# Cross-attention and expert layer: the first shift ahead of the masks, key parts by another queue, sums judged earlier

## What was changed

In the steps ahead of the first slot, the shift and the first values step move in front of the second and third mask transposes, with other numbers of fill products. VectorE takes the first shift's parts from PSUM, and SyncE sends each part as soon as it is there. Two mask loads instead of one stand ahead of the loads of x, Wv and bv. The third part of the first head group's keys is sent by ScalarE's queue instead of GpSimd's, and counts on the semaphore of the other parts. `negblk` is made behind the first query step. At the end, VectorE judges the sums ahead of the step `b2` of the last sequence, and the verdict is multiplied and taken ahead of the last eight expert products. The last output transfer has a semaphore of its own, which is waited for in a new block behind the branch.

```diff
@@ -48,7 +48,7 @@
 DOWN_SLOTS = [57, 57, 59, 59, 61, 61, 63, 63]
 BUFFERS = 9
 WARM = 8
-FILL = {("kT", 3): 2, ("maskT", 0): 2, ("maskT", 1): 6, ("shift", 0): 4, ("maskT", 2): 8}
+FILL = {("kT", 3): 4, ("maskT", 0): 8, ("shift", 0): 2, ("v", 0): 2, ("maskT", 1): 2, ("maskT", 2): 6}
 AHEAD = 6
 EXP_LAG = 2
 
@@ -84,8 +84,8 @@
 
 
     before = [("bias", 0, 0), ("ctxT", 0, 0), ("xnT0", 0, 0), ("ctxT", 0, 1), ("q", 0, 0), ("kT", 0, 0), ("ctxT", 0, 2),
-              ("kT", 0, 1), ("ctxT", 0, 3), ("kT", 0, 2), ("kT", 0, 3), ("maskT", 0, 0), ("maskT", 0, 1), ("shift", 0, 0),
-              ("v", 0, 0), ("maskT", 0, 2)]
+              ("kT", 0, 1), ("ctxT", 0, 3), ("kT", 0, 2), ("kT", 0, 3), ("maskT", 0, 0), ("shift", 0, 0), ("v", 0, 0),
+              ("maskT", 0, 1), ("maskT", 0, 2)]
 
 
 
@@ -252,6 +252,8 @@
                 return n - len(free) if n >= len(free) else None
             return n - 1
 
+        last_out = ctx.enter_context(nc.semaphore("last_out"))
+
         def attempt(ctx, exact):
 
 
@@ -435,19 +438,25 @@
                                          ).then_inc(ks_in[hg], 16)
 
                 def place_shift(b):
-                    sp.wait_ge(shift_ready, b + 1)
+                    if b > 0:
+                        sp.wait_ge(shift_ready, PARTS + b)
                     for i in range(PARTS):
+                        if b == 0:
+                            sp.wait_ge(shift_ready, i + 1)
                         sp.dma_start(qstack[i:i + RT + 1:RT, b], shift_part[i][:, :]).then_inc(shift_in, 16)
 
                 load_ctx(0)
 
                 for i in range(NK4):
                     sp.wait_ge(ctx_in[i], 16)
-                load_mask(0, 0, 1)
+                load_mask(0, 0, 2)
+                if exact:
+
+                    sp.wait_ge(last_out, 16)
                 sp.dma_start(xs[:, TT:NT, :], x[1:B].rearrange("b (t p) d -> p (b t) d", p=P)).then_inc(x_in, 16)
                 for dst, src in ((wv[:, :], Wv), (bv_all[:, :], rows(bv, P))):
                     sp.dma_start(dst, src).then_inc(w_in, 16)
-                load_mask(0, 1, 3)
+                load_mask(0, 2, 3)
                 stack_keys(0, 0)
                 place_shift(0)
 
@@ -477,9 +486,11 @@
                         sp.wait_ge(result_ready, b)
                         sp.dma_start(out[b - 1].rearrange("(t p) d -> p t d", p=P),
                                      xs[:, (b - 1) * TT:b * TT, :]).then_inc(out_done, 16)
+                sp.wait_ge(out_done, 16 * (B - 1))
                 sp.wait_ge(result_ready, B)
-                sp.dma_start(out[B - 1].rearrange("(t p) d -> p t d", p=P), xs[:, (B - 1) * TT:, :]).then_inc(out_done, 16)
-                sp.wait_ge(out_done, 16 * B)
+                sp.dma_start(out[B - 1].rearrange("(t p) d -> p t d", p=P), xs[:, (B - 1) * TT:, :]).then_inc(last_out, 16)
+                if exact:
+                    sp.wait_ge(last_out, 16 * 2)
 
 
             @block.gpsimd
@@ -525,15 +536,6 @@
                     for kp in range(PARTS):
                         for a in range(2):
                             pool.dma_start(*query_rows(0, 1, kp, a)).then_inc(qs_in[0], 16)
-
-                def stack_last_parts():
-
-                    pool.wait_ge(ksplit_done, 1)
-                    for head in range(HG):
-                        pair, a = head // 2, head % 2
-                        row = RT * a + ROW0[PARTS - 1]
-                        pool.dma_start(kstack[row:row + HD, pair, :],
-                                       kpart[PARTS - 1][head * HD:(head + 1) * HD, :]).then_inc(k2_in, 16)
 
                 def send_rest():
 
@@ -556,7 +558,7 @@
                     if b > 0:
                         pool.wait_ge(ks_in[HG - 1], 16 * KDMAS * b)
                     if b == 1:
-                        pool.wait_ge(k2_in, 16 * HG)
+                        pool.wait_ge(ks_in[0], 16 * KDMAS)
                     link(nc.gpsimd.tensor_copy(kpart[0][:, :], kT[:, :]))
 
                     pool.wait_ge(ub_ready, b + 1)
@@ -588,7 +590,6 @@
 
 
                 send_first()
-                stack_last_parts()
                 pool.wait_ge(ve_ready, 2)
                 nc.gpsimd.tensor_tensor(rstd[:, TT:NT], var_eps[:, TT:NT], minus_half[:, TT:NT],
                                         ALU.pow).then_inc(rstd_ready, 1)
@@ -732,11 +733,10 @@
 
                 def stacked(b, hg):
 
-                    pe.wait_ge(ks_in[hg], 16 * (KDMAS * (b + 1) - (HG if hg == 0 else 0)))
+                    pe.wait_ge(ks_in[hg], 16 * KDMAS * (b + 1))
                     if hg == 0:
                         if b == 0 and not exact:
                             keep_busy(3)
-                        pe.wait_ge(k2_in, 16 * HG)
                         pe.wait_ge(ones_in, 16 * 2)
                         if b == 0 and not exact:
                             keep_busy(3)
@@ -882,9 +882,9 @@
                         for unit in first_half:
                             ffn_unit(B - 1, unit)
                 for unit in mixed[2:] + last_half:
+                    if unit == last_half[0]:
+                        misc_step(len(steps) - 1, *steps[-1])
                     ffn_unit(B - 1, unit)
-
-                misc_step(len(steps) - 1, *steps[-1])
 
 
             @block.scalar
@@ -948,6 +948,15 @@
                                                  accum_out=sumsq[:, t:t + 1]).then_inc(sq_done, 1)
                             act.wait_ge(sq_done, b * TT + t + 1)
 
+                def stack_last_parts():
+
+                    act.wait_ge(ksplit_done, 1)
+                    for head in range(HG):
+                        pair, a = head // 2, head % 2
+                        row = RT * a + ROW0[PARTS - 1]
+                        act.dma_start(kstack[row:row + HD, pair, :],
+                                       kpart[PARTS - 1][head * HD:(head + 1) * HD, :]).then_inc(ks_in[0], 16)
+
                 def exps(g):
                     k = KEYS[g % NCH]
                     act.wait_ge(masked_done, g + 1)
@@ -974,6 +983,9 @@
                     nc.scalar.activation(layer_e, layer_e, ACT.Gelu).then_inc(gelu_done, 1)
 
 
+                if exact:
+
+                    act.wait_ge(last_out, 16)
                 act.dma_start(xs[:, 0:TT, :], x[0].rearrange("(t p) d -> p t d", p=P)).then_inc(x0_in, 16)
                 act.dma_start(wq[:, :], Wq).then_inc(q_in, 16)
                 act.dma_start(bias_rows[EF:EF + 1, :], rows(bq, 1)).then_inc(bias_in, 16)
@@ -983,6 +995,8 @@
                 nc.scalar.activation(junk[:, 0:1], ident[:, 0:1], ACT.Copy)
                 for n, (kind, b, i) in enumerate(before):
                     misc_step(n, kind, b, i)
+                    if kind == "maskT" and i == 0:
+                        stack_last_parts()
                 for b in range(B):
                     for slot in range(SLOTS):
 
@@ -1115,23 +1129,34 @@
                                                 misc[0:k, 0:w * D].rearrange("p (c h d) -> p c h d", c=w, d=HD),
                                                 bvv, ALU.add).then_inc(dve_took, 1)
                     elif kind == "shift":
-                        if b > 0:
-
-                            dve.wait_ge(shift_in, 16 * PARTS * b)
+                        if b == 0:
+                            if exact:
+
+                                nc.vector.memset(shift[:, :], 0.0).then_inc(dve_took, 1)
+                                dve.wait_ge(dve_took, by_vector[n])
+                                whole = shift[:, :]
+                            else:
+                                whole = misc[0:H, 0:S]
+                            nc.vector.tensor_copy(shift_part[0][:, :], whole).then_inc(shift_ready, 1)
+                            dve.wait_ge(shift_ready, 1)
+                            last = nc.vector.tensor_tensor(shift[:, :], whole, shift_part[0][:, :], ALU.subtract)
+                            if exact:
+                                link(last)
+                            else:
+                                last.then_inc(dve_took, 1)
+                                dve.wait_ge(dve_took, by_vector[n])
+                            nc.vector.tensor_copy(shift_part[1][:, :], shift[:, :]).then_inc(shift_ready, 1)
+                            dve.wait_ge(shift_ready, 2)
+                            nc.vector.tensor_tensor(shift_part[2][:, :], shift[:, :], shift_part[1][:, :],
+                                                    ALU.subtract).then_inc(shift_ready, 1)
+                            return
+
+                        dve.wait_ge(shift_in, 16 * PARTS * b)
                         if exact:
 
                             nc.vector.memset(shift[:, :], 0.0).then_inc(dve_took, 1)
                         else:
                             nc.vector.tensor_copy(shift[:, :], misc[0:H, 0:S]).then_inc(dve_took, 1)
-                        if b > 0:
-
-                            return
-                        dve.wait_ge(dve_took, by_vector[n])
```

(36 more changed lines are left out.)

## The program it belongs to

```python
def layer(x, ctx, mask, ...):            # x [4, 256, 128], ctx [4, 1601, 128], float32
    n = layernorm(x)
    q, k, v = heads(n @ Wq + bq), heads(ctx @ Wk + bk), heads(ctx @ Wv + bv)   # 16 heads of 8
    s = q @ k.T / sqrt(128) + mask * -1e9
    x = x + (softmax(s) @ v).merge() @ Wo + bo
    n = layernorm(x)
    g = l2norm(n @ Wp.T) @ l2norm(sim).T / temperature          # 8 experts
    comb = softmax over the two largest gates, 0 elsewhere
    h = gelu(einsum("bsd,edf->ebsf", n, W1) + b1)               # 512 hidden
    return x + sum_e comb[e] * (h[e] @ W2[e] + b2[e])
```

## Baseline

| | us |
|---|---|
| median of 3 runs | 453.01 (452.06 to 454.5) |
| the profiled execution | 448.35 |
| its span in the profile | 446.3 |
| TensorE busy | 392.3 (88%) |
| VectorE busy | 360.8 (81%) |
| ScalarE busy | 314.5 (70%) |
| GpSimd busy | 81.1 (18%) |
| mean granted TensorE clock | 0.963 |

### One profiled run, no edit

How to read it: one execution, slowest core, us unless ns; L and a number is a source line. 1 busy time by engine, 2 the same in 40 slices (tenths; PEclk the granted TensorE clock), 3 DMA queues, 4 the chain that set the end, 5 groups by cost and what they waited for, 6 DMA issues and landing times.

```text
span 446.3 us, 9686 instructions
## 1 busy us (share of the span) xinstructions
PE 392.3 (88%) x3772; PEld 227.2 (51%) x3772; DVE 360.8 (81%) x593; ACT 314.5 (70%) x405; POOL 81.1 (18%) x156
## 2 busy tenths in 40 slices
PE   6697988589878999998999999999989999988893
PEld 5473323134333555654664555645635565466783
DVE  3767898989789799997988899988899988946332
ACT  2526786669757889777977898688976996865350
POOL 6432035191000011910001205600001000001000
PEclk9998996889899999999999999999989999999998
DMA  6655379804536000044352000134300000000000
GB/s 154 181 136 130 76 239 312 156 2 107 110 65 159 7 2 1 1 111 104 62 119 67 1 1 2 39 84 70 64 14 1 1 1 1 3 0 13 0 1 17
DMA packets 25543, 29.22 MB, mean 65 GB/s; under 512 B 4247, under 2 KB 19597, under 8 KB 25493
## 3 DMA queue, kind: packets, MB, share of 16 engines
q1 hardware_dynamic: 23408, 24.99, 23.4%
q0 software_dynamic: 1616, 3.35, 3.4%
q10 hardware_dynamic: 468, 0.21, 0.2%
HBM read 16.61 MB, written 1.84 MB: 41 GB/s over the span
## 4 chain that ended last, share of the span: by engine, by line
PE 62%; DVE 21%; issue 7%; ACT 3%; SPq 3%; DMA 3%; DVEq 0%; ACTq 0%
PE pv L805 16%; DVE tiles L1248 13%; PE ffn L836 12%; PE ffn L826 10%; PE score L754 10%; PE misc L665 2%; DMA mask_nat<-in_mask_Bx1xSxS_ff_dram 2%; PE misc L681 2%; PE pv L844 2%; PE misc L672 2%; ACT tiles L954 1%; SPq L449 1%; PE misc L659 1%; DVE kmax L1072 1%; DVE xs L1334 1%
## 5 line engine op out<-in xcount | busy, mean ns | idle before, releaser
L1248 DVE TENSOR_TENSOR tiles<-score,maskT 128x1024 f32<-128x1024 f32 (+1 forms) x208 | 248.8, 1218 | 23.9 <-PE score L754 20.6
L954 ACT ACTIVATE tiles<-tiles 128x1024 f32<-128x1024 f32 (+1 forms) x208 | 209.0, 1051 | 19.6 <-DVE tiles L1248 18.4
L805 PE MATMUL pv<-tiles,vals 128*9 128x256 f32 (+1 forms) x1664 | 115.0, 396 | 0.9 <-DVE osum L1308 0.8
L754 PE MATMUL score<-qstack,kstack 51*128 51x256 bf16 (+1 forms) x832 | 84.0, 284 | 14.1 <-DVE tiles L1248 14.1
L754 PEld LDWEIGHTS score<-qstack,kstack 51*128 51x128 bf16 (+1 forms) x832 | 25.2, 97 | 83.3 <-issue 44.6
L836 PE MATMUL ffn<-w,hid 128*128 128x128 f32 x512 | 64.7, 279 | 2.1 <-DVE xs L1334 1.3
L826 PE MATMUL ffn<-xn2T,w 128*128 128x256 f32 x256 | 64.3, 390 | 0.5 <-DVE xs L1334 0.5
L836 PEld LDWEIGHTS ffn<-w,hid 128*128 128x128 f32 x512 | 59.8, 192 | 6.8 <-issue 3.3
L805 PEld LDWEIGHTS pv<-tiles,vals 128*9 128x9 f32 (+1 forms) x1664 | 36.1, 91 | 48.5 <-issue 22.6
L826 PEld LDWEIGHTS ffn<-xn2T,w 128*128 128x128 f32 x256 | 45.3, 190 | 11.9 <-issue 3.9
L963 ACT ACTIVATE hid<-ffn,bias_cols 128x256 f32<-128x256 f32 x64 | 26.7, 468 | 31.1 <-PE ffn L826 29.8
(11 more groups left out here) (186 smaller groups left out, 289.0 us busy)
## 6 DMA issues: line engine op xcount, KB each, us to landing
mask_nat<-in_mask_Bx1xSxS_ff_dram SPq DMA_DIRECT2D x24, 256.0 KB, 4.0
kstack<-kpart SPq DMA_DIRECT2D x64, 75.0 KB
kstack<-kpart SPq DMA_DIRECT2D x64, 50.0 KB
ctx_nat<-in_ctx_dram SPq DMA_DIRECT2D x12, 256.0 KB, 3.7
w<-in_L_ffn_W_dram SPq DMA_DIRECT2D x1, 2048.0 KB, 11.6
kstack<-kpart SPq DMA_DIRECT2D x60, 25.0 KB
q_three<-hid POOLq DMA_DIRECT2D x4, 192.0 KB, 6.2
qstack<-q_three POOLq DMA_DIRECT2D x2, 288.0 KB, 8.3
```

What stands on the lines that cost most here:

```text
L754: last = nc.tensor.matmul(to[0:k, a * BANK + j * S:a * BANK + (j + 1) * S], kstack[rt, pair, ch * P:ch * P + k], qstack[rt, b, pair], star ...
L805: last = nc.tensor.matmul(pv[32 * j:32 * j + HD + 1, 0:S], vals[0:k, ch, 4 * hg + j, :], tiles[0:k, g % NB, at:at + S], start=(ch == 0), s ...
L954: nc.scalar.activation(tiles[0:k, g % NB, :], tiles[0:k, g % NB, :], ACT.Exp).then_inc(exp_done, 1)
L1248: return nc.vector.tensor_tensor(tiles[0:k, buffer, :].rearrange("p (h s) -> p h s", h=4), scores[0:k, :].rearrange("p (h s) -> p h s", h= ...
```

## On the chip

Faster: a run takes 0.61% less time than it did.

| | before | after |
|---|---|---|
| median, 22 executions of each, us | 451.87 | 449.59 |
| ratio, 95% interval | 1 | 0.9939 (0.9914 to 0.9963) |
| profiled execution, us | 448.35 | 450.06 |
| its span, us | 446.3 | 448.3 |
| TensorE busy, us | 392.3 | 396.6 |

The account below looks back on a forecast made before the run. It took TensorE's own queue to bound the opening, busy TensorE and VectorE the middle, and judging and verdict the end; -1.2 - 2.3 + 0.3 + 0.3 + 0.4 = -2.5 us gave 450.5 us; predicted 450.4, range 447.8 to 452.8 us.

Parts of the forecast that it names:

- its own sum: Whole kernel: -1.2 - 2.3 + 0.3 + 0.3 + 0.4 = -2.5 us, from 453.0 to 450.5 us.
- the 1.2 us of the opening: Opening through the middle: of a first score 1.5 us sooner, perhaps 1.2 us is passed on.
- The main cause, at the end: End: 2.05 us of judging and verdict leave, output transfer runs beside the verdict's reading; together 2.3 us less.
- The new block: Very end: one more block costs 0.4 us, by estimate.
- Judging and verdict in their new place: Judging before the last gates' bias add costs 0.3 us; the verdict's transpose before the last expert products 0.3 us.
- The prediction's own terms for the end: End: 2.3 us less; given back 0.3 us for judging, 0.3 us for the verdict's transpose, 0.4 us for the block.
- the step that failed: Opening: key and shift parts go out 2 to 3 us earlier, fills stay last, first score 1.5 us sooner.
- The forecast of 28.8 us for the first score: Opening: the first score starts near 28.8 us, 1.5 us sooner.
- the 2.2 us reckoned with: Opening: the shift's product waits for its input alone and comes about 2.2 us earlier.
- Whether the slots pass an earlier start on: Middle: busy on TensorE and VectorE, it should pass on perhaps 1.2 us unless the granted clock eats it.
- its case for slower: Fills no longer cover TensorE's wait, clock falls among first scores, block costs over 2 us: 454.5 us; slower chance 0.08.

Follow-up runs that it names:

- second comparison: The changed kernel once more, unaltered, beside the kernel before on one chip: ratio 0.9965 (0.9923 to 1.0007), 450.21 us beside 451.74 us.

## Review

### Why the prediction was right on the time, and wrong on the opening

The time was predicted at 450.4 us from 453.0, a gain of 2.6 us or 0.6% (its own sum gives 450.5 us). Measured were 449.59 us from 451.87 us, by the ratio 0.9939 a gain of 2.8 us (1.7 to 3.9); a second comparison gave 1.6 us, with an interval from 3.5 us faster to 0.3 us slower. What the runs account for is less, 0.8 to 1.1 us, and it is made at the end of the kernel, where the check of the sums no longer stands behind the last result: the engines are through the barrier there 0.90 us behind that result instead of 2.65 us. No gain of the new opening was measured. With the new end alone the kernel took 449.46 us beside 451.01 us (ratio 0.9974, 0.9940 to 1.0007); with the new opening alone 450.85 us beside 451.01 us (0.9996, 0.9953 to 1.0039). That the total was met although half of its sum, the 1.2 us of the opening, isn't found is in part luck.

- **The main cause, at the end: right in mechanism, too large in size.** The prediction took away 2.3 us: 2.05 us of judging and verdict, and 0.25 us for the output transfer, which was to run beside the reading of the verdict. Behind VectorE's last result the barrier came 1.75 us sooner. The 0.25 us weren't there to be had, for before the transfer had landed 1.91 us behind the last result, under the judging; and of the judging's time some came back, as the barrier now waits for the transfer's issue, which ends 0.50 us behind the last result. Both parts of the change are needed: with the judging moved and the transfer still waited for ahead of the barrier, the barrier came after 2.32 us, for the transfer takes 1.83 us to land and had been hidden behind the judging; that kernel was no faster than before (ratio 1.0016, 0.9979 to 1.0054).
- **The new block: mis-sized.** It was put at 0.4 us, from no row, and takes 0.87 us of the span in the changed kernel (0.67 to 1.19 in four profiles). Part of it may come back: the time behind the span is 1.75 us with it, within 0.2 us, and 2.05 us on average over 52 executions of the kernel before, up to 2.88 us. But two other kernels without the block had 1.81 and 1.92 us, so this return is between nearly nothing and 0.4 us.
- **Judging and verdict in their new place: 0.09 us, not 0.6 us.** From the last mask addition to the last result it is 48.39 us instead of 48.30 us, in executions at full clock. The judging lies almost wholly beside the bias products and their latency, and the verdict's transpose, 0.27 us on TensorE, in slack of the stretch.
- **The sum at the end.** 1.75 less, 0.87 more, 0.09 more: 0.8 us less, and 1.1 us if 0.30 us behind the span are counted. The prediction's own terms for the end come to 1.3 us less. TensorE's branch over the exact attempt, between barrier and block, scatters from 3.37 to 3.85 us, whatever the kernel.
- **The opening: the step that failed.** The prediction had the first score 1.5 us sooner, because the key and shift transfers, sent 2 to 3 us earlier, would have landed and the fills (products that only keep TensorE busy) would stay the last thing. The third key part was indeed sent 2.6 us sooner, but the last part of the first keys landed at 26.80 us, as before (26.88 us); in three more profiles with the new way of sending it was 27.1 to 27.7 us, in two more with the old one 27.6 and 27.8 us. And all parts now count on one semaphore, whose wait stands ahead of the last 12 fills, 2.9 us of them, where before three of the 12 ran ahead of the wait for the third part. So landing and fills set the start: TensorE waited 1.04, 0.22 and 0.60 us in three profiles of the new opening, and the first score began at 29.78, 30.36 and 30.70 us, beside 30.37, 30.32 and 31.46 us in three of the old one.
- **The forecast of 28.8 us for the first score** would have been met without the wait of 1.04 us in the changed kernel's first profile: 28.74 us. That would have been luck: the shift came 3.2 us sooner instead of the 2.2 us reckoned with, 1.4 us of it from a wait for `negblk` that the prediction didn't see, and the surplus went into products at half clock, as the values step with 1.66 us instead of 1.06 us.
- **Whether the slots pass an earlier start on.** They do where the clock is alike. In the profiled pair the 0.6 us of earlier start were gone by VectorE's ninth score tile (46.95 against 46.89 us), since the granted clock fell to half near 37 us instead of near 41 us. But the kernel with the old opening and the new end had the early fall too, and the changed kernel in a second profile had the late one: the fall belongs to the execution, and costs 0.6 us with either opening. Beside that kernel with the old opening (first score 30.32 us, ninth tile 47.43 us) the changed one (29.78 and 46.95 us) kept 0.5 us. The prediction named a fall of the clock among the first scores, in its case for slower.
- **Without the 12 fills** the first score began at 27.4 us, 3.0 us sooner than before, and the ninth tile ended at 46.88 us: all of it lost, to half clock from 26.7 to 36.9 us, which set in while TensorE stood idle for the last key part, and to a mask load not yet there. The kernel took 0.9963 of the time of before, and with the fills, on the same chip, 0.9965.
- **What stays open.** 0.8 to 1.1 us are accounted for, 2.8 us were measured first. The second comparison gave a ratio of 0.9965 and the two halves multiply to 0.997, so that the rest may be scatter. The mean clock of the executions compared was 0.004 higher than before's there, and 0.005 higher with the new opening alone, which was no faster for it; whether the new opening helps the clock wasn't settled.

### What to carry to other kernels

Two things that end together hide each other: before taking a check off the end, look for the transfer that lands under it, and move both. A transfer that is sent earlier need not land earlier, so look at the landing before counting on it. An earlier start has to be followed to a place where both kernels stand at the same work, here the ninth tile, and in executions whose clock falls alike, or the clock's scatter is taken for an effect of the change. Fill products behind the last wait put the start off by their full time; without them the clock fell, and nothing was gained either. Where executions differ by more than the gain, count from a landmark inside the program, as here from VectorE's last result, and let a kernel that is identical up to that landmark tell what belongs to the execution.

### What the runs showed of the hardware

- A branch over a large piece of program, here the whole exact attempt, cost 3 to 4 us on every engine. TensorE's own record of it is 3.37 to 3.85 us long in seven profiles. Those of the others are 50 to 73 ns long, but in the four profiles with a block behind the branch their next record starts 3.1 to 4.4 us after it. The Trainium skill, "Advanced Engine Details and Errata", section on control flow timing, puts a compare-and-branch at about 108 ns; the measurement decides here. That the engines wait for instructions from memory is likely but was not tested. The branch is more than half of what is left behind the last result.
- The time between the last record and the end of the execution scattered over 1.3 us without the small block at the end and over 0.2 us with it. The engines whose records end at the branch would, by the 3.1 to 4.4 us above, by estimate go on up to 1 us past the end of the span where no block gathers them; that this is the scatter wasn't tested.
- With the third key part issued by ScalarE's queue from 19.8 to 23.1 us, the last part of the first keys landed at 26.80 us; with it issued by GpSimd's from 22.4 to 24.6 us, at 26.88 us. Why the earlier issue brought no earlier landing wasn't tested.
- The granted clock of the same instructions differed between executions: 0.50 from 135 to 140 us in one, 1.00 in another, for 2.7 us; and one fall near 37.5 or near 41 us, for 0.6 us. At the start, four transposes took 0.60 us at 7.2 us in one execution of the changed kernel and 1.06 us at 8.1 us in another. The Trainium skill, "TensorE: Matmul & The Clock Gate", part 1, says of the warm-up at a kernel's start that it varies from run to run of one kernel; these two executions agree.
